# Silu and rstd on ScalarE in one window of table loads a unit, in a fused scan and FFN kernel

## The edit

u and the gates are made by Silu on ACT, straight from PSUM; the Tanh and the DVE operations go, and with them the factor 2 in the hidden values. Once a unit ACT has a window: it loads Silu's table, makes the four gates of one unit and u of the unit two ahead, loads Softplus' table, makes dt of that unit, and loads the table with Exp and Ln. rstd is exp(-0.5 ln(var + eps)) on ACT, right behind the variance (only the tail keeps POOL's power). x, u and dt are made two units ahead, with their loads and replications. Decay banks rotate over all groups of all units. Gate and up share two PSUM banks by parity. One ring of states grows from 4 to 6 groups, and every slot in `AT` is set anew; the first unit has places of its own. Cut to its core:

```diff
-BANK_OF = [k % DECAYS if k < GROUPS - 1 else 1 for k in range(GROUPS)]
+def bank_of(unit, k):
+    return 1 if unit == UNITS - 1 and k == GROUPS - 1 else (GROUPS * (unit - UNITS + 1) + k) % DECAYS
-ODD_STATES = 4
+ODD_STATES = 6
-HIDDEN_SCALE = 2.0
+HIDDEN_SCALE = 1.0
 AT = {
-    "pe x": 0, "pe conv": (1, 2), "pe z": 4, "pe B": (10, 15, 3, 7), "pe C": (7, 8, 10, 12),
-    "pe sum": (7, 11, 15, 2), "pe r": 2, "pe xq": 13, "pe tiles": 14, "pe hq": 2, "pe down": (5, 6),
-    "act x": 1, "act tanh": 3, "act dt": 5, "act C": (8, 10, 12, 14),
-    "act r": 3, "act r variance": 3, "act x1": 5, "act xq": 13, "act tiles": 14, "act hq": 3,
-    "act variance": 8, "act y": 11, "act x square": 9, "act h square": 8,
-    "dve u": 4, "dve dtx": 6, "dve tiles": 15,
-    "dve x quant": {0: (7, False), 1: (7, False), 2: (8, True), 5: (10, False)},
-    "dve h quant": {0: (3, False), 1: (3, False), 2: (4, False), 5: (9, False)},
-    "pool r norm": 4, "pool x norm": 8, "pool xq": 10, "pool h norm": 6, "pool norm": 8,
-    "pool h sum": 12, "pool h codes": 14, "pool hq": GROUPS,
+    "pe x": 11, "pe conv": (13,), "pe z": 15, "pe B": (13, 1, 5, 9), "pe C": (4, 5, 7, 10),
+    "pe sum": (7, 11, GROUPS, GROUPS), "pe r": 4, "pe xq": 12, "pe gate": (13, 13, 14, 14),
+    "pe up": (15, 15, GROUPS, GROUPS), "pe hq": 4, "pe down": (7, 8), "act x": 12, "act window": 15,
+    "act C": (4, 7, 8, 10), "act r": 1, "act r variance": 3, "act x1": 3, "act xq": 12, "act hq": 4,
+    "act variance": 10, "act y": 11, "act x square": 7, "act h square": 7, "dve db": (15, 3, 7, 11), "dve dtx": 1,
+    "dve tiles": (GROUPS, GROUPS, GROUPS + 1, GROUPS + 1),
+    "dve x quant": {0: (4, False), 1: (5, True), 2: (5, False), 5: (8, False)},
+    "dve h quant": {0: (1, False), 1: (4, False), 2: (5, True), 5: (8, False)}, "pool x norm": 3, "pool xq": 8,
+    "pool h norm": 3, "pool h sum": 11, "pool h codes": 15, "pool hq": GROUPS,
 }
# ScalarE
-                    nc.scalar.activation(gate_tanh[:, i % 2, :], gate_bank(f, i)[:, 0:INNER], ACT.Tanh,
-                                         scale=0.5).then_inc(tanh_g_done, 1)
+            def window(b, o, f):
+
+                tables(SILU)
+                if f is not None:
+                    silu_of(f, 0)
+                    silu_of(f, 1)
+                if b is not None:
+                    u_of(b, o)
+                if f is not None:
+                    silu_of(f, 2)
+                    silu_of(f, 3)
+                if b is not None:
+                    tables(SOFTPLUS)
+                    dt_of(b)
+                tables(EXP_LN)
+            def rstd_of(u, n):
+
+                var, log_var, rstd = norm_bufs[n]
+                act.wait_ge(var_done[n], u.at(1, 1))
+                nc.scalar.activation(log_var[:], var[:], ACT.Ln, bias=eps[:, 0:1]).then_inc(ln_done[n], 1)
+                act.wait_ge(ln_done[n], u.at(1, 1))
+                nc.scalar.activation(rstd[:], log_var[:], ACT.Exp, scale=-0.5).then_inc(rstd_done[n], 1)
# VectorE
-                    nc.vector.scalar_tensor_tensor(
-                        out=hidden[:, i, :], in0=gate_tanh[:, i % 2, :], scalar=1.0, in1=gate_bank(f, i)[:, 0:INNER],
-                        op0=ALU.add, op1=ALU.mult).then_inc(silu_done, 1)
-            def u_of(a, o):
-                nc.vector.scalar_tensor_tensor(
-                    out=u_feat[o][:], in0=tanh_c[:], scalar=1.0, in1=ps_prep[:],
-                    op0=ALU.add, op1=ALU.mult).then_inc(u_done, 1)
# GpSimd
-                if slot == AT["pool r norm"]:
-                    norm(f, 0)
-                    if h is not None and k == AT["pool norm"]:
-                        norm(h, 1)
# TensorE
+            def gate_of(f, i):
+
+                if i == 0:
+                    pe.wait_ge(xq_evac, f.at(1, 1))
+                elif i > 1:
+                    pe.wait_ge(silu_done, f.at(TILES, i - 1))
+                elif f.beyond(2):
+                    pe.wait_ge(y_done, f.at(1, -1))
+            def up_of(f, i):
+
+                pe.wait_ge(*((silu_done, f.at(TILES, 3 + i)) if i < 2 else (hidden_done, f.at(TILES, i - 1))))
```

More of the change, by code:

```diff
@@ L69, with prep_places @@
 CODE_SCALE = TIE_DOWN * TIE_DOWN
[L70 removed]
+HIDDEN_SCALE = 1.0
+EXP_LN, SILU, SOFTPLUS = 6, 18, 24
 AT = {
[L78 to L91 removed]
+    "pe x": 11, "pe conv": (13,), "pe z": 15, "pe B": (13, 1, 5, 9), "pe C": (4, 5, 7, 10),
[7 more added lines that the diff above has]
+    "pool h norm": 3, "pool h sum": 11, "pool h codes": 15, "pool hq": GROUPS,
+}
+FIRST = {**AT,
+    "pe x": 1, "pe conv": (1, 2), "pe z": 4, "pe C": (7, 10, 10, 11), "act x": 1, "act window": 4,
+    "act C": (7, 8, 9, 10), "dve dtx": 6,
+}
+NEAR = {**AT, "pe xq": 12, "pe tiles": 13, "act tables": 14, "act tiles": 14, "dve tiles": (16, 17, 18, 19)}
 def places(f):
     return NEAR if f.first == UNITS - 2 else AT
+def prep_places(u):
+    return FIRST if u.first == 1 else AT
 DVE_GATE, DVE_QUANT = 2, 2
[L99 removed]
+POOL_CODES = 2
 PREP_MM, PREP_EVAC = 3 + SETS, 1 + SETS
@@ L134, in run @@
     for i in range(UNITS):
-        step(*(Unit(i + n) if 0 <= i + n < UNITS else None for n in (1, 0, -1, -2, -3)), i % 2)
+        step(*(Unit(i + n) if 0 <= i + n < UNITS else None for n in (2, 1, 0, -1, -2, -3)), i % 2)
     tail(*(Unit(UNITS - n) for n in (1, 2, 3)), (UNITS - 1) % 2)
@@ L384, in build @@
         xq_evac = sem("xq_evac")
-        tanh_g_done = sem("tanh_g_done")
+        ln_done = [sem(f"ln_done{n}") for n in range(2)]
         silu_done = sem("silu_done")
@@ L485, in store, with step @@
                              y_out[o][:].rearrange("p (q d) -> p q d", d=D)).then_inc(stored[o], 16)
-            def step(a, s, f, g, h, p):
+            def step(b, a, s, f, g, h, p):
+                if b is not None:
+                    load(b, p)
                 if a is not None:
-                    if a.beyond(2):
-                        load(a, 1 - p)
-                        load_halo(a, 1 - p)
                     replicate(a, 1 - p)
+                if b is not None:
+                    load_halo(b, p)
                 if h is not None:
@@ L520, in _, with tables @@
             nc.scalar.activation(table_in[:, 0:1], x_feat[0][:, 0:1], ACT.Exp)
+            act.wait_ge(masks, 4)
+            def tables(which):
+                act.add_instruction(mybir.InstLoadActFuncSet(
+                    act_func_set_id=which, name=nc.get_next_instruction_name(), engine=mybir.EngineType.Activation))
             def decay(s, k, p):
@@ L525, in decay @@
                     act.wait_ge(dt_in[c], s.at(16 * STATES, 16 * STATES))
-                if s.beyond(1) or BANK_BEFORE[k] >= 0:
-                    act.wait_ge(scan_done, s.at(GROUPS, BANK_BEFORE[k] + 1))
-                nc.scalar.activation(ps_decay[BANK_OF[k]][:], dt_rep[p][:, c, 0, :], ACT.Exp,
+                i = s.at(GROUPS, k)
+                if BANK_FREE[i]:
+                    act.wait_ge(scan_done, BANK_FREE[i])
+                nc.scalar.activation(ps_decay[BANK_OF[i]][:], dt_rep[p][:, c, 0, :], ACT.Exp,
                                      scale=aneg[:, c, m:m + 1]).then_inc(decay_done, 1)
@@ L578, in setup_weights @@
                                              scale=CODE_SCALE / HIDDEN_SCALE).then_inc(wt_taken, 1)
[L580 to L607, removed]
@@ new lines, in x_of, with u_of @@
+            def x_of(a, o):
+                act.wait_ge(prep_mm, a.at(PREP_MM, 1))
+                if a.beyond(2):
+                    act.wait_ge(sum_done, a.at(SETS, 1 - 2 * SETS))
+                nc.scalar.activation(x_feat[o][:, 1:UNIT + 1], ps_prep[:], ACT.Copy).then_inc(prep_evac, 1)
+            def u_of(a, o):
+                act.wait_ge(prep_mm, a.at(PREP_MM, 2))
+                if a.beyond(2):
+                    act.wait_ge(b_mm, a.at(SETS, -SETS))
+                nc.scalar.activation(u_feat[o][:], ps_prep[:], ACT.Silu).then_inc(u_done, 1)
@@ new lines, in dt_of, with c_of @@
+            def dt_of(a):
+                act.wait_ge(dtx_done, a.at(1))
+                for c in range(QUADS):
+                    act.wait_ge(dt_in[c], a.at(16 * STATES))
+                act.wait_ge(prep_mm, a.at(PREP_MM, 3))
+                nc.scalar.activation(dtx[:, 0, :], ps_prep[:], ACT.Softplus, bias=bz[:]).then_inc(dt_out, 1)
+                nc.scalar.activation(ps_prep[:], ps_prep[:], ACT.Softplus, bias=bz[:]).then_inc(dt_done, 1)
+            def c_of(a, o, m):
+                act.wait_ge(prep_mm, a.at(PREP_MM, 4 + m))
+                if m == 0 and a.beyond(2):
+                    act.wait_ge(product_done, a.at(PAIRS, -PAIRS))
+                nc.scalar.activation(c_rep[o][:, m, :], ps_prep[:], ACT.Identity,
+                                     bias=bbc_rep[:, 1, m:m + 1]).then_inc(prep_evac, 1)
@@ new lines, in silu_of @@
+            def silu_of(f, i):
+                act.wait_ge(gate_mm, f.at(2 + TILES, 3 + i))
+                if i == 0 and f.beyond(1):
+                    act.wait_ge(h_norm_done, f.at(1))
```

(139 more changed lines are left out.)

99 lines of the change are left out of this document (43 added, 56 removed).

## What the kernel has to compute

```python
u = silu(conv3(x))                        # taps over time
B, C = split(u @ W_bc + b_bc)
dt = softplus((u @ W_dt + b_dt) @ W_dtp + b_dtp)
h[t] = exp(A * dt[t]) * h[t-1] + B[t] * x[t] * dt[t]      # per channel and state
y = sum_n C[t] * h[t] + x * D
x1 = layernorm(x + y)
g, v = fp4(x1) @ fp4(w_gate).T, fp4(x1) @ fp4(w_up).T     # fp4: blocks of 16
out = layernorm(x1 + fp4(silu(g) * v) @ fp4(w_down).T)
```

## The kernel as it stood

| what | value |
|---|---|
| time, median of 3 runs | 360.41 us (359.44 to 362.7) |
| profiled execution, time | 361.11 us |
| its span | 359.3 us |
| DVE busy | 320.5 us (89%), 366 instructions |
| POOL busy | 282.0 us (78%), 170 instructions |
| PE busy | 265.8 us (74%), 1130 instructions |
| ACT busy | 229.7 us (64%), 505 instructions |
| granted TensorE clock, mean | 0.91 |

### Profiler output for the unedited kernel

The page is one execution under the profiler, slowest core; times in us unless marked ns, Lnnn a source line. Parts: engine busy times, 40 slices in busy tenths (PEclk is TensorE's granted clock), DMA queues, the critical chain, the costliest instruction groups (busy, mean ns, idle before and its releaser), DMA issues.

```text
span 359.3 us, 4013 instructions
## 1 busy us (share of the span) xinstructions
PE 265.8 (74%) x1130; PEld 124.7 (35%) x1130; DVE 320.5 (89%) x366; ACT 229.7 (64%) x505; POOL 282.0 (78%) x170
## 2 busy tenths in 40 slices
PE   2778668677847788787878889878978682768672
PEld 1223122212312235333443345234523450437372
DVE  4867979999999999999999999999999999856860
ACT  3463763965587558974798569856996376254444
POOL 0093665679378999999989999899989999952662
PEclk9957898899998999989998999899989897697998
DMA  3660470083007400660048003900290000000002
GB/s 51 159 151 1 88 175 2 0 190 73 0 2 161 104 1 2 132 160 0 3 105 188 0 2 74 214 4 4 47 212 6 0 0 24 6 4 0 29 2 58
DMA packets 19262, 21.86 MB, mean 61 GB/s; under 512 B 6112, under 2 KB 15144, under 8 KB 19240
## 3 DMA queue, kind: packets, MB, share of 16 engines
q1 hardware_dynamic: 18520, 21.05, 25.9%
q10 hardware_dynamic: 720, 0.56, 0.8%
HBM read 2.72 MB, written 2.10 MB: 13 GB/s over the span
## 4 chain that ended last, share of the span: by engine, by line
POOL 24%; PE 20%; ACT 18%; issue 14%; DVE 14%; SPq 6%; DMA 3%; ACTq 1%; DVEq 0%; POOLq 0%
POOL product L825 10%; DVE states L1101 6%; SPq L479 6%; PE ps_prep L1410 5%; POOL qh_magic L846 3%; POOL qh_norm L841 3%; ACT ps_decay L528 3%; DMA dt_rep<-dtx 3%; DVE db L1081 3%; ACT r_feat L614 2%; PE ps_y L1388 2%; POOL rstd L835 2%; POOL qx_magic L846 2%; PE ps_f L1440 2%; POOL qx_norm L841 2%
## 5 line engine op out<-in xcount | busy, mean ns | idle before, releaser
L825 POOL TENSOR_TENSOR product<-states,c_rep 128x1024 f32<-128x1024 f32 x58 | 136.8, 2365 | 28.9 <-DVE states L1101 28.8
L528 ACT ACTIVATE ps_decay<-dt_rep,aneg 128x512 f32<-128x512 f32 x128 | 87.0, 691 | 45.2 <-DVE states L1101 38.5
L1081 DVE SCALAR_TENSOR_TENSOR db<-ps_b,bbc_rep,dt_rep 128x2048 f32<-128x2048 f32 x31 | 72.5, 2339 | 4.4 <-DMA dt_rep<-dtx 3.4
L1101 DVE TENSOR_TENSOR_SCAN states<-ps_decay,db 128x512 f32<-128x512 f32 x64 | 75.3, 1202 | 0.2
L1101 DVE TENSOR_TENSOR_SCAN states<-ps_decay,states,db 128x512 f32<-128x512 f32 x52 | 64.3, 1261 | 0.3 <-POOL product L825 0.2
L1430 PE MATMUL ps_b<-u_feat,wbc_rep 128*128 128x512 f32 x64 | 41.6, 738 | 15.9 <-DVE db L1081 15.9
L1423 PE MATMUL ps_prep<-u_feat,wbc_rep 128*128 128x512 f32 x56 | 34.5, 701 | 14.0 <-ACT c_rep L606 13.9
L1388 PE MATMUL ps_y<-product,gather 128*32 128x512 f32 x248 | 33.9, 619 | 3.7 <-POOL product L825 3.4
L1459 PE MATMUL ps_f<-gate_t,xq_t 128*128 128x352 f32 x48 | 20.6, 511 | 12.4 <-DVE hidden L1151 8.2
L1410 PE MATMUL ps_prep<-x_feat,tap_diag 128*128 128x512 f32 x42 | 23.6, 674 | 4.6 <-issue 4.6
L633 ACT ACTIVATE gate_tanh<-ps_f 128x352 f32<-128x352 f32 x26 | 12.1, 464 | 20.5 <-PE ps_f L1459 18.7
(11 more groups left out here) (245 smaller groups left out, 537.4 us busy)
## 6 DMA issues: line engine op xcount, KB each, us to landing
dt_rep<-dtx SPq DMA_DIRECT2D x124, 128.0 KB, 2.4
x_tok<-in_L_attn_x SPq DMA_DIRECT2D x8, 256.0 KB, 3.2
out<-y_out SPq DMA_DIRECT2D x7, 256.0 KB, 2.6
dt_rep<-dtx ACTq DMA_DIRECT2D x4, 128.0 KB, 3.7
out<-y_out SPq DMA_DIRECT2D x2, 128.0 KB, 2.0
hidden<-in_L_ffn_w_down SPq DMA_DIRECT2D x1, 176.0 KB, 3.5
x_feat<-in_L_attn_x SPq DMA_DIRECT2D x8, 0.5 KB, 2.8
hidden<-in_L_ffn_w_gate SPq DMA_DIRECT2D x1, 128.0 KB, 2.7
```

The lines of the kernel that those rows point to most:

```text
L528: nc.scalar.activation(ps_decay[BANK_OF[k]][:], dt_rep[p][:, c, 0, :], ACT.Exp, scale=aneg[:, c, m:m + 1]).then_inc(decay_done, 1)
L825: nc.gpsimd.tensor_tensor(product[:, j % PRODUCTS], groups(s, 2 * j, 2), over(c_rep[p][:, j // SET_PAIRS, :], 2), ALU.mult).then_inc(produ ...
L1081: nc.vector.scalar_tensor_tensor(out=db[m % DB][:], in0=over(ps_b[:], QUADS), scalar=bbc_rep[:, 0, m:m + 1], in1=dt_rep[p][:, :, 1, :], op ...
L1101: nc.vector.tensor_tensor_scan(out=groups(s, k, 1)[:, 0, :], data0=ps_decay[BANK_OF[k]][:], data1=db[k // QUADS % DB][:, k % QUADS, :], in ...
```

## Forecast, written ahead of the run

It took DVE and POOL together to bound the middle units, at 37.2 us each. Seven units at 2 us less give 14, the tail 0.5: 360.4 - 14 - 0.5 gives 346 us, 8 times in 10 within 340 to 355.

## Measured

Faster: a run takes 3.5% less time than it did.

The kernel after takes 348.27 us in the median (347.52 to 348.81) beside 360.54 us of the kernel before, each the median of four runs; the ratio is 0.965, with a 95% interval of 0.960 to 0.970. The profiled spans are 346.3 and 359.3 us.

The account below looks back on a forecast made before the run.

Parts of the forecast that it names:

- Two engines bound the time, and taking work from both lowers it: Middle of the kernel: of 40 us DVE is busy 39.49 and POOL 38.86; a unit loses 2.67 and 2.43 us.
- DVE comes to 34.0 us a unit, and a unit to 35.2, 2 us less: Middle units: DVE falls from 36.7 to 34.0 us, the floor; with four engines near it, a unit takes 35.2.
- Seven units give 14 us, the tail 0.5: Whole kernel: seven units save 2 us each; the tail loses four DVE operations but gains at most 0.5 us.
- The stretch on ACT with three table loads and no decay, some 7.6 us, is covered by 10 us of other DVE work: ACT's window each unit: about 7.6 us without decays, while DVE has some 10 us of other work.
- The way to a slower kernel: ACT's window waits for gates' matmuls behind POOL's late xq; DVE stands still 3 us a unit: 367 us; slower, 0.08.
- ACT comes to 29.6 us a unit: ACT, per unit: from 27.2 us, one more table load (1.28 us) and four tiny ln and exp operations.

## Afterwards

### Why the prediction was right, and where its steps were not

The forecast was 346 us and faster; 348.3 us was measured. The main cause of the outcome is that two limits were lowered at once. The kernel before had DVE with 36.7 us and POOL with 36.1 us of work in a unit of 37.1 us, and beside that a chain of waits about as long, round through TensorE, ACT and POOL. Leaving the DVE products of Tanh and POOL's power out of the old order gave 361.5 us, no gain; the new order with as much DVE work as before gave 362.9 us, no gain; both together give 348.3 us. That DVE's work is one limit and that the old order holds another is shown by these runs; what the second consists of is read from the chain of waits and not shown by a run.

- **Two engines bound the time, and taking work from both lowers it: right about DVE, less so about POOL, and incomplete.** In the new order it holds: with the DVE work put back the kernel took 362.9 us, 14.6 more; with POOL's power put back it took 352.9 us, 4.6 more, of which the middle units hold 2.2 us. In the old order the same relief moved nothing: the mean unit stayed at 37.1 us while DVE idled 4.5 of 40 us. A part of that is TensorE's clock, as two of these units ran at a mean granted clock of 0.91 and took 38.3 us; but two at full clock still took 36.2 and 37.1 us. The forecast counted engine sums and didn't follow the chain of waits round one unit. It would have seen there POOL's last product, the sum, the convolution, dt between two table loads, and the codes return after 37.2 us. It gave the new slots no part in the gain; they are one of its two conditions. The new order makes x, u and dt a unit earlier, and so dt and its loads no longer stand between the convolution and the codes of one unit. How the old loop divides stays open: without dt's table loads, with the engines relieved, the old order took 352.8 us, but at a higher granted clock than with them.
- **DVE comes to 34.0 us a unit, and a unit to 35.2, 2 us less: mis-sized.** The middle units came to 35.61 us, 1.5 us less. The term that failed is DVE's work, which came to 35.1 us a unit (39.45 of 40 us): the removed 2.67 us are gone, but the code scale of the hidden values rose from 0.55 to 1.74 us in the median, as its new place falls on a POOL product. The unit came near the forecast by luck, as 1.2 us had been left for waits and only 0.5 us were needed. With this operation one slot later a unit took 34.61 us and the kernel 344.1 us.
- **Seven units give 14 us, the tail 0.5: the sum is near, its parts are not, which is luck.** The span lost 4.7 us in the first two units, 7.6 us in five middle ones and 2.3 us in the tail, and the last unit took 1.6 us back. The first two units were to gain by DVE's relief like the others, but they kept their gain (30.5 and 30.8 us beside 34.8 and 32.6 before) with the DVE work put back. The tail gains at its start, not in the DVE operations that the forecast named: from the last scan to the first norm's output of the last unit it took 10.6 us where it had taken 13.0, with a chain of waits through POOL's last codes of x; behind that point it took 37.2 us beside 37.1. The gain at the start and in the tail made good much of what the middle fell short by.
- **The stretch on ACT with three table loads and no decay, some 7.6 us, is covered by 10 us of other DVE work: right.** It lasts 8.2 us, and DVE waits 0.45 us in it. The way to a slower kernel, that this stretch waits for the gates' matmuls and DVE stands still for 3 us, did not come about.
- **ACT comes to 29.6 us a unit: right.** It is busy 33.34 of 40 us, which is 29.7 us in a unit of 35.61.

### What to carry to other kernels

Before counting what an engine saves, follow the chain of waits once round the period: a loop through half-idle engines can be as long as the fullest engine's work, and then relief of that engine and a new order are each worth nothing alone. Test both corners, the new order with the old load and the old order with the new load; here the two runs that gained nothing said more than the one that did. After laying slots out anew, compare the mean duration of every group with that of before, as an operation can grow though its code is the same. And before two traces are compared unit by unit, set the granted clock of each unit beside its length: here middle units of one kernel that differed in it differed by 1.2 us and more in length.

### What the runs showed of the hardware that was not expected

The code scale of the hidden values, a bf16 tensor_scalar of 128x1408 on DVE, in and out of SBUF, waits for a POOL operation that is under way, and its wait shows as busy time. The timelines of POOL and of DVE, after:

```profile
175.86 2.36 POOL L878 TENSOR_TENSOR product<-states,c_rep 128x1024 f32<-128x1024 f32 x1
...
176.79 1.81 DVE L1089 TENSOR_SCALAR qh_magic<-qh_magic 128x1408 bf16<-128x1408 bf16 x1
...
315.27 0.52 DVE L1089 TENSOR_SCALAR qh_magic<-qh_magic 128x1408 bf16<-128x1408 bf16 x1
```

POOL's product ends at 178.22 us and the DVE operation at 178.60, 0.38 us later, though it takes 0.52 us by itself in the tail. In the kernel before it started at 187.25 us beside a POOL operation that ended at 187.47, and ended at 187.85, again 0.38 us later:

```profile
186.42 1.05 POOL L854 TENSOR_TENSOR qx_norm<-x,qx_inv 128x512 f32<-128x512 f32 x1
...
187.25 0.60 DVE L1041 TENSOR_SCALAR qh_magic<-qh_magic 128x1408 bf16<-128x1408 bf16 x1
```

Not every operation of this kind waits. The code scale of x, a bf16 tensor_scalar of 128x528 that reads a blocked view, started at 71.44 us in the kernel after, within a product that ran from 70.43 to 72.78, and took its usual 0.40 us. The scans and the operation that makes their second input (db), which read a PSUM operand, keep their durations beside POOL (1.20 to 1.26 and 2.33 us in the mean). The Trainium skill, "Trainium Architecture — The Big Picture", section "What this means for kernel authors", says that the port pair shared by DVE and GpSimd is an exclusive lock and no split of bandwidth. By that rule the operation waits for the whole of POOL's rest, and for the 1408-wide one the trace agrees with the 0.38 us seen behind two different POOL operations.

A table load costs 1.28 us of ACT's time here and no more: in the window shown it starts within 0.02 us of the end of the decay at 188.69 us, and the next Silu starts at 190.00, within 0.02 us of its end. The Trainium skill, "ScalarE: Activation LUTs", section "What ACT_TABLE_LOAD costs", has about 2.66 us for a switch with its drain. The measurement decides: by the page's figure, an estimate, three loads would have made the window 4.1 us longer.
